# Reordered DMA issue, waits ahead of bulk loads, and a last pass in pairs of blocks, in a fused scan and feed-forward kernel

**Profile.** The page is one execution under the profiler, slowest core; times in us unless marked ns, Lnnn a source line. Parts: engine busy times, 40 slices in busy tenths (PEclk is TensorE's granted clock), DMA queues, the critical chain, the costliest instruction groups (busy, mean ns, idle before and its releaser), DMA issues.

```text
span 2655.0 us, 48911 instructions
## 1 busy us (share of the span) xinstructions
PE 2483.1 (94%) x13442; PEld 2094.3 (79%) x13442; DVE 2207.0 (83%) x3740; ACT 2187.8 (82%) x4109; POOL 1998.0 (75%) x2185
## 2 busy tenths in 40 slices
PE   5668999999999999999999999999999999999987
PEld 4557888888888888888888888888888888887775
DVE  7999888897979889797988979889797988978631
ACT  4768889898988979798898988889898898988643
POOL 4777778787877877887787788778787887878622
PEclk8789999999999999999999999999999999999998
DMA  7532333332333333333233333324333333333232
GB/s 267 183 104 79 133 108 110 114 128 102 120 129 108 113 113 120 113 120 133 86 126 110 123 117 116 127 91 136 98 126 123 104 123 102 133 107 112 92 129 82
DMA packets 105502, 315.81 MB, mean 119 GB/s; under 512 B 11520, under 2 KB 28800, under 8 KB 104704
## 3 DMA queue, kind: packets, MB, share of 16 engines
q1 hardware_dynamic: 105152, 311.84, 34.4%
HBM read 294.49 MB, written 20.45 MB: 119 GB/s over the span
## 4 chain that ended last, share of the span: by engine, by line
PE 41%; DVE 23%; issue 15%; ACT 14%; POOL 5%; DVEq 1%; ACTq 0%; DMA 0%; POOLq 0%; SPq 0%
PE bank L1027 24%; DVE h L1290 13%; PE ysum L1060 7%; ACT decay L840 4%; POOL drive L626 3%; PE bank L966 3%; PE bank L1014 3%; ACT L692 2%; DVE raw_a L1241 2%; DVE bank L1174 1%; DVE bank L1203 1%; PE bank L1040 1%; PE bank L991 1%; PE bank L952 1%; PE bank L940 1%
## 5 line engine op out<-in xcount | busy, mean ns | idle before, releaser
L1290 DVE TENSOR_TENSOR_SCAN h<-decay,state,drive 128x256 f32<-128x256 f32 x2048 | 1378.9, 731 | 197.6 <-ACT decay L840 170.9
L626 POOL TENSOR_TENSOR drive<-b_all,du 128x512 f32<-128x512 f32 x1024 | 1307.4, 1288 | 275.6 <-DVE h L1290 273.1
L840 ACT ACTIVATE decay<-delta,a_neg 128x256 f32<-128x256 f32 x2048 | 876.1, 467 | 153.7 <-DVE h L1290 120.9
L1060 PE MATMUL ysum<-ident,h 128*128 128x128 f32 x4096 | 534.3, 277 | 75.7 <-DVE h L1290 59.5
L1060 PEld LDWEIGHTS ysum<-ident,h 128*128 128x128 f32 x4096 | 477.6, 143 | 137.9 <-DVE h L1290 71.9
L1027 PE MATMUL bank<-b_hi,ring 128*128 128x512 f32 x1024 | 413.9, 404 | 18.6 <-POOL b_lo L586 9.4
L586 POOL TENSOR_TENSOR a_lo<-raw_a,a_hi 128x1024 fp32r<-128x1024 f32 x128 | 305.2, 2386 | 155.5 <-ACT a_hi L812 140.0
L1027 PE MATMUL bank<-a_hi,ring 128*128 128x512 f32 x1024 | 407.4, 398 | 10.7 <-DVE u L1174 9.8
L1027 PE MATMUL bank<-b_lo,ring 128*128 128x512 f32 x1024 | 402.6, 393 | 0.0
L1027 PE MATMUL bank<-a_lo,ring 128*128 128x512 f32 x1024 | 400.2, 391 | 0.0
L1014 PE MATMUL bank<-fx,ring 128*128 128x512 f32 x1024 | 285.5, 414 | 15.9 <-DVEq L1231 6.1
(11 more groups left out here) (99 smaller groups left out, 3339.5 us busy)
## 6 DMA issues: line engine op xcount, KB each, us to landing
ring<-w_scratch SPq DMA_DIRECT2D x320, 512.0 KB, 3.2
b_all<-b_scratch SPq DMA_DIRECT2D x128, 512.0 KB, 5.1
ring<-w_scratch SPq DMA_DIRECT2D x64, 256.0 KB, 2.7
stage<-in_w_ffn SPq DMA_DIRECT2D x20, 512.0 KB, 9.7
w_scratch<-in_w_ffn SPq DMA_DIRECT2D x20, 512.0 KB, 10.7
xT<-in_x_t SPq DMA_DIRECT2D x32, 256.0 KB, 2.7
x_tok<-in_x SPq DMA_DIRECT2D x32, 256.0 KB, 5.1
xr_old<-xr_new SPq DMA_DIRECT2D x16, 512.0 KB, 4.2
```

The source lines that it names most:

```text
L626: nc.gpsimd.tensor_tensor(drive[:, j % PAIRS], b_all[:, st:st + 2, :], du[:, g:g + 1, :].broadcast_to([P, 2, T]), ALU.mult).then_inc(drive ...
L840: nc.scalar.activation(decay[decay_slot(t)][:, k], delta[:, g, :], ACT.Exp, scale=a_neg[:, g, st:st + 1]).then_inc(decay_done, 1)
L1060: mm = nc.tensor.matmul(ysum[:, g % 2, c, :], h[:, i % HS, k, c * P:(c + 1) * P], ident[:], start=(i % 8 == 0 and k == 0 and c == 0), stop ...
L1290: nc.vector.tensor_tensor_scan(h[:, i % HS, 2 * second + k, :], decay[decay_slot(t)][:, k], drive[:, j % PAIRS, k, :], state[:, b, g, st:s ...
```

**Timings so far.**

- median of 3 runs: 2653.44 us (2652.9 to 2657.75)
- profiled execution: its time / its span: 2656.75 us / 2655.0 us
- busy share: PE, DVE, ACT, POOL: 94%, 83%, 82%, 75%
- mean granted clock of TensorE: 0.977
- chain that ended last, by engine: PE 41%, DVE 23%, issue 15%, ACT 14%, POOL 5%
- costliest groups: scan on DVE 1378.9 us, `drive` on POOL 1307.4 us, `decay` on ACT 876.1 us
- HBM traffic: 119 GB/s over the span

**Computes.**

```python
def attn(x):                                   # 512 channels, 16 states
    xh, z = split(x @ W_in + b_in)
    xh = silu(depthwise_conv4(xh) + conv_b)
    B = (xh @ W_x + b_x)[..., 16:]             # one row of tokens for each state
    delta = softplus(xh @ W_dt + b_dt)
    h[t] = exp(delta[t] * A) * h[t-1] + delta[t] * B[t] * xh[t]
    y = (h.sum(states) + xh * D) * silu(z)
    return y @ W_out + b_out
def ffn(x):                                    # ternary weights, 1024 hidden
    h = silu(x @ w1.T * w1_s) * (x @ w2.T * w2_s)
    h = gelu(h @ h1.T * h1_s)
    h = gelu(h @ h2.T * h2_s)
    return h @ w3.T * w3_s
x = layernorm(x + attn(x))
x = layernorm(x + ffn(x))
```

**Change tried.**

- SyncE's program: the loads of B's rows for the second sequence stand earlier (34, 32, 36 become 27, 28, 30), ahead of refills 1 and 3; refill 1 stands at 92 for 90, refills 12 and 13 at 128 for 122 and refill 14 at 129 for 127, behind the loads of B's rows for the first sequence; the load of x transposed stands one half step later.
- In the first periods, the loads of weights for the test and the copies to scratch wait until GpSimd has made as many `drive` tiles as the half step at which they stand.
- ScalarE begins the softplus of the first sequence's groups 0 and 1 (`SP_IN`) at -9 for -6, which puts it ahead of its evacuation of B (`B`, -9).
- In the last tile alone, Gelu of the second layer's last four blocks and their rounding go by pairs; VectorE makes the low part of the last pair in place of GpSimd; and VectorE applies the last norm to the second sequence while ScalarE applies it to the first, each sequence with a store of its own.

```diff
@@ -49,7 +49,7 @@
     ("A", 7): 89, ("V", 7): 98, ("H1", 7): 114, ("H2", 7): 136,
 }
 ACT_AT = {
-    ("XH", 0, 0): -27, ("YSUM", 0, 0): 20, ("Z", 0, 0): 9, ("SP_IN", 0, 0): -6,
+    ("XH", 0, 0): -27, ("YSUM", 0, 0): 20, ("Z", 0, 0): 9, ("SP_IN", 0, 0): -9,
     ("SP_OUT", 0, 0): -5, ("XH", 0, 1): -26, ("YSUM", 0, 1): 34, ("Z", 0, 1): -5, ("SP_IN", 0, 1): 3,
     ("SP_OUT", 0, 1): 3, ("B", 0): -9, ("ROOT", 0): 40, ("NORM", 0): 58, ("FX", 0): 63,
     ("XH", 1, 0): 12, ("YSUM", 1, 0): 52, ("Z", 1, 0): 29, ("SP_IN", 1, 0): 26, ("SP_OUT", 1, 0): 27,
@@ -83,13 +83,13 @@
     ("SCALE", 0): 53, ("SCALE", 1): 77, "SCALE2": 163,
 }
 SP_AT = {
-    ("LOAD_XT", 0): -36, ("LOAD_XT", 1): 5, ("STORE_B", 0): -8, ("LOAD_B", 0, 0): -6, ("LOAD_B", 0, 1): -4, ("LOAD_B", 0, 2): -2,
+    ("LOAD_XT", 0): -35, ("LOAD_XT", 1): 5, ("STORE_B", 0): -8, ("LOAD_B", 0, 0): -6, ("LOAD_B", 0, 1): -4, ("LOAD_B", 0, 2): -2,
     ("LOAD_B", 0, 3): 0,
-    ("LOAD_X", 0): -40, ("STORE_B", 1): 26, ("LOAD_B", 1, 0): 26, ("LOAD_B", 1, 1): 34, ("LOAD_B", 1, 2): 32,
-    ("LOAD_B", 1, 3): 36, ("LOAD_X", 1): 0, "MOVE_X1": 111, "STORE": 167, ("REFILL", 0): 81, ("REFILL", 1): 90,
+    ("LOAD_X", 0): -40, ("STORE_B", 1): 26, ("LOAD_B", 1, 0): 26, ("LOAD_B", 1, 1): 27, ("LOAD_B", 1, 2): 28,
+    ("LOAD_B", 1, 3): 30, ("LOAD_X", 1): 0, "MOVE_X1": 111, "STORE": 167, ("REFILL", 0): 81, ("REFILL", 1): 92,
     ("REFILL", 2): 86, ("REFILL", 3): 99, ("REFILL", 4): 104, ("REFILL", 5): 104, ("REFILL", 6): 104,
     ("REFILL", 7): 105, ("REFILL", 8): 106, ("REFILL", 9): 108, ("REFILL", 10): 113, ("REFILL", 11): 115,
-    ("REFILL", 12): 122, ("REFILL", 13): 122, ("REFILL", 14): 127, ("REFILL", 15): 131, ("REFILL", 16): 135,
+    ("REFILL", 12): 128, ("REFILL", 13): 128, ("REFILL", 14): 129, ("REFILL", 15): 131, ("REFILL", 16): 135,
     ("REFILL", 17): 136, ("REFILL", 18): 137, ("REFILL", 19): 137, ("REFILL", 20): 140, ("REFILL", 21): 142,
     ("REFILL", 22): 143, ("REFILL", 23): 146,
 }
@@ -369,6 +369,8 @@
         rs_link2 = sem("rs_link2")
         rs_ready2 = sem("rs_ready2")
         o_ready = sem("o_ready")
+        low_last = sem("low_last")
+        o_last = sem("o_last")
         o_stored = sem("o_stored")
         sp_passed = sem("sp_passed")
         pool_passed = sem("pool_passed")
@@ -433,6 +435,9 @@
 
         def is_first(n):
             return isinstance(n, int) and n <= 0
+
+        def is_last(e):
+            return isinstance(e, int) and e == LAST
 
         @block.sync
         def _(sp):
@@ -528,9 +533,11 @@
                         sp.dma_start(xr_old[:], xr_new[:]).then_inc(x1_moved, 16)
                     e = due(p, t, SP_AT["STORE"])
                     if e is not None:
-                        sp.wait_ge(o_ready, 2 * TB * e + 2 * TB)
+                        sp.wait_ge(o_ready, 2 * TB * e + (TB if is_last(e) else 2 * TB))
                         sp.sem_inc(sp_passed, 1)
                         for b in range(2):
+                            if is_last(e) and b == 1:
+                                sp.wait_ge(o_last, TB)
                             sp.dma_start(out[b, bass.ds(e * T, T), :].rearrange("(c p) d -> p c d", p=P),
                                          xr_old[:, b]).then_inc(o_stored, 16)
                     for c in range(CHUNKS):
@@ -544,11 +551,14 @@
 
                     for i in reload(p, t):
                         sp.wait_ge(bits_put, i + 1)
+
+                        sp.wait_ge(drive_done, RELOAD_AT[i])
                         load_piece(i + STAGES)
                     if isinstance(p, int):
                         if PERIOD * p + t == LATE_AT:
                             load_late()
                         if PERIOD * p + t in COPY_AT:
+                            sp.wait_ge(drive_done, PERIOD * p + t)
                             copy_chunk(COPY_AT.index(PERIOD * p + t))
                         if PERIOD * p + t == RING_AT:
                             sp.wait_ge(w_copied, 16 * CHUNKS)
@@ -581,6 +591,8 @@
                                         ).then_inc(du_done, 1)
 
             def low_part(e, layer, k):
+                if is_last(e) and layer == 2 and k == KH // 2 - 1:
+                    return
                 lo, raw, hi = (b_lo, raw_b, b_hi) if layer == 1 else (a_lo, raw_a, a_hi)
                 pool.wait_ge(high[layer], KH * e + 2 * k + 2)
                 nc.gpsimd.tensor_tensor(lo[:, 2 * k:2 * k + 2, :], raw[:, 2 * k:2 * k + 2, :],
@@ -799,15 +811,37 @@
 
             def curve(e, layer, k):
                 raw = raw_b if layer == 1 else raw_a
+                if ends_in_pairs(e, layer, k):
+                    curve_pairs(e)
+                    return
                 part = CURVED[k]
                 wait_all_freed(act, e, [(f"H{layer}", o) for o in part])
                 part = raw[:, part[0]:part[-1] + 1, :]
                 nc.scalar.activation(part, part, ACT.Gelu).then_inc(curved[layer - 1], 1)
                 away[0] = True
 
+            def ends_in_pairs(e, layer, k):
+                return is_last(e) and layer == 2 and k == len(CURVED) - 1
+
+            def curve_pairs(e):
+
+                o0 = CURVED[-1][0]
+                for k in range(2):
+                    part = range(o0 + 2 * k, o0 + 2 * k + 2)
+                    wait_all_freed(act, e, [("H2", o) for o in part])
+                    both = raw_a[:, part[0]:part[0] + 2, :]
+                    nc.scalar.activation(both, both, ACT.Gelu).then_inc(curved[1], 1)
+                    act.wait_ge(curved[1], len(CURVED) * e + len(CURVED) + k)
+                    for o in part:
+                        nc.scalar.copy(a_hi[:, o, :], raw_a[:, o, :]).then_inc(high[2], 1)
+                act.preload_act_table_set(EXP_LN)
+                away[0] = False
+
             def curved_high(e, layer, o):
                 raw, hi = (raw_b, b_hi) if layer == 1 else (raw_a, a_hi)
                 k = [o in part for part in CURVED].index(True)
+                if ends_in_pairs(e, layer, k):
+                    return
                 act.wait_ge(curved[layer - 1], len(CURVED) * e + k + 1)
                 nc.scalar.copy(hi[:, o, :], raw[:, o, :]).then_inc(high[layer], 1)
 
@@ -822,7 +856,7 @@
 
             def apply_norm2(e):
                 act.wait_ge(rs_ready2, e + 1)
-                for c in range(2 * TB):
+                for c in range(TB if is_last(e) else 2 * TB):
                     part = xr_old[:, c // TB, c % TB]
                     nc.scalar.activation(part, part, ACT.Identity, bias=rs2[:, 4, c:c + 1],
                                          scale=rs2[:, 3, c:c + 1]).then_inc(o_ready, 1)
@@ -1030,7 +1064,10 @@
 
                 def out_part(e, j):
                     dst = [claim(e, ("W3", t)) if j == 0 else bank[BANK["W3", t]] for t in range(2)]
-                    pe.wait_ge(low[2], KH * e + 2 * j + 2)
+                    if is_last(e) and j == 3:
+                        pe.wait_ge(low_last, 1)
+                    else:
+                        pe.wait_ge(low[2], KH * e + 2 * j + 2)
                     wt = weights(e, CHUNKS - 4 + j)
                     for t in range(2):
                         for c in range(TB):
@@ -1253,6 +1290,10 @@
                     dve.wait_ge(late_in, 48)
                     dve.sem_inc(dve_passed, 1)
                 dve.wait_ge(x1_moved, 16 * e + 16)
+                if is_last(e):
+                    dve.wait_ge(high[2], KH * e + KH)
+                    nc.vector.tensor_tensor(a_lo[:, KH - 2:, :], raw_a[:, KH - 2:, :], a_hi[:, KH - 2:, :].bitcast(F32),
+                                            ALU.subtract).then_inc(low_last, 1)
                 for t in range(2):
                     src = wait_full(dve, e, ("W3", t))[:].rearrange("p (c d) -> p c d", c=TB)
                     nc.vector.tensor_tensor(src, src, s3[:].rearrange("p (o d) -> p o d", o=1)
@@ -1331,6 +1372,11 @@
                         make_flag()
 
             for_periods(dve, period)
+
+            dve.wait_ge(rs_ready2, LAST + 1)
+            for c in range(TB):
+                nc.vector.tensor_scalar(xr_old[:, 1, c], xr_old[:, 1, c], rs2[:, 3, TB + c:TB + c + 1],
+                                        rs2[:, 4, TB + c:TB + c + 1], ALU.mult, ALU.add).then_inc(o_last, 1)
 
 
 _OUT = ((2, 4096, 256), "float32")
```

**Predicted.** TensorE was taken to bound the steady state, closely followed by the loop of scan, decay and drive. Tail 5.5 plus softplus 5 made 10.5 us, of which 9 were kept: 2644.5 us, range 2632 to 2652.

**After the run.** Run time stayed within half a per cent, down by 0.42%.

The changed kernel takes 2644.78 us (median of 6 runs, 2638.93 to 2646.59) against 2654.49 us (6 runs, 2652.61 to 2657.75) before: ratio 0.9958, 95% interval 0.9945 to 0.9971. The profiled execution has a span of 2643.6 us, before 2655.0 us.

The account below looks back on a forecast made before the run.

Parts of the forecast that it names:

- the two terms: Whole kernel: 5.5 us at the end of the last tile plus 5 us from the earlier softplus, 10.5 us.
- the tail: End of the last tile, a single chain: 0.95 + 1.15 + 2.4 + 0.98 = 5.5 us saved.
- The other, 5 us in the periods: Earlier softplus fills ScalarE's wait for B's product: about a quarter of 1.3 us over sixteen periods, 5 us.
- a quarter of a 1.3 us wait: ScalarE's wait for B's product each period: only about a quarter counted, since ScalarE does not end the period.
- GpSimd waits for B's rows only once, for 0.3 us: Over the whole span GpSimd's idle time ended on B's load once; bringing B's rows forward frees almost nothing.
- the way to a slower kernel: Softplus ahead of B and later refills each hold TensorE 0.8 us a period: 2661 us; slower by over 0.2%: 0.07.
- The saving of half the last products: Last products, 5.59 us: half runs earlier, second pair's part waits about 0.4 us, so 2.4 us saved.
- the first three terms of the forecast: Last tile: Gelu by pairs 0.95 us, low part on VectorE 1.15, half the last products earlier 2.4.
- The waits ahead of bulk loads: First periods: the paced bulk loads were put at zero gain.

**Why the total was right and its parts were not.**

**The time.** The forecast was 2644.5 us, faster, and 2644.8 us were measured. That the two agree within 0.3 us is luck. Of the two terms the tail holds within about 1 us. The other, 5 us in the periods, has its size only as the remainder of a gain of 11 us and a loss that was not foreseen.

**The main cause.** Two things make the kernel faster by 9.7 us, and a third takes part of it back. First, ScalarE does the softplus of the first sequence earlier, where it used to stand 1.3 us a period for B's product, and no longer between two decays that the scan waits for: with that one table entry changed and nothing else the kernel took 2642.5 us against 2653.5, and each period in the loop was 0.89 us shorter. In the changed kernel 0.37 us of it is left, because three refills are sent late. Second, the last pass is 5.4 us shorter from its first output product to the end (18.7 us for 24.1), 1.1 us of it by a clock that fell in the execution before; alone it took 2649.95 us against 2653.51.

**The earlier softplus: right mechanism, wrong size.** It was booked as a quarter of a 1.3 us wait, 0.33 us a period, because ScalarE does not end the period on average. At that point it does: the trace before has a scan that waits 1.20 us for a decay, behind four softplus operations. Moved, they shorten the way from half step 44 to half step 60 of a period by 0.52 us, until `drive` becomes the later input, and the way across the turn of the loop by another 0.37, where VectorE's pause at the loop's branch is that much shorter. So 0.89 us a period, 9.8 us over the eleven turns of the loop and 11 us in the kernel's time. The busy shares could not tell this; the releaser of the one scan did.

**SyncE's order: not zero but a loss.** It was argued that GpSimd waits for B's rows only once, for 0.3 us, so nothing moves. That the loads of B's rows gain nothing was right as far as the runs show: all of SyncE's new order alone cost 24 us, three refills of it alone 26, so the rest moves nothing beyond the noise. It is these refills, 12, 13 and 14, that cost time: sent together from 2.1 us before VectorE branches back to the head of the loop (before, one refill was sent 0.5 us ahead of it), those three entries alone made the kernel 26 us slower (2679.2 us), with VectorE standing 5 to 6.8 us at most turns for nothing that the profile shows as a release. Put back in the changed kernel, they gave 2640.4 us, ratio 0.9938 to before, where the changed kernel has 0.9958, and 0.78 us a period for 0.37: theirs is most of what the softplus's 0.89 us lost. The forecast had named the softplus ahead of B and the late refills as the way to a slower kernel, 13 us by TensorE's waits. The softplus did the reverse, and the size was half of what the refills cost alone. TensorE did stand longer (46.8 us for 22.6 in these periods), but its pause ends 3.5 us after VectorE's held scan has begun, at every turn: VectorE is the engine that was held first.

**Why the loss is small in the changed kernel.** With the softplus put back to its old place in the changed kernel it took 2676.6 us, and VectorE's stalls stood at ten of eleven turns; with it, one stall of 5.2 us is left, at 943 us. So the earlier softplus keeps most of the loss away. The traces show where: VectorE's pause between its branch and its next instruction is 3.89 us in the mean in the changed kernel and 5.34 us with the softplus put back. They also show what differs in time: VectorE comes to its branch 1.5 us after the first of the late refills is sent, and not 2.1. Why half a microsecond there decides over 1.5 us stays open.

**What the stall is.** It is the time between an engine's branch at the end of the loop and its next instruction. Every turn has it, in the kernel before as well: the mean is 3.85 us for VectorE and 3.67 us for ScalarE. With the three refills late and nothing else changed, VectorE's became 5.18 and ScalarE's 2.64 us. So no stall went from one engine to the other; with the time at which the refills are sent, one pause grew and the other shrank. The Trainium skill, page "Runtime: NRT & Kernel Launch", section "Instruction fetch mechanics", says that a taken branch to code outside the current window must fetch it by DMA before the engine goes on. The trace agrees in place, one pause at each of the eleven turns of the loop, and in time: at all 30 turns, in four kernels, where VectorE's scan waited for nothing that the profile shows as a release, it began 2.0 to 2.1 us after the last packet of the instruction queue (q14) had started. That the refills hold up just this fetch is not shown: in VectorE's pause other transfers took 74% of the DMA engines' time with SyncE's order alone, but 96% in the changed kernel, whose pause is shorter.

**The tail: right in its terms, a little large in size.** Forecast 5.5 us, found 5.4 in the trace, 4.4 of it without the fall of the clock, and 3.7 (1.3 to 6.1) in the time of the last pass alone. The terms are there: Gelu of a pair 1.06 us for 1.93, the low part 1.23 us on VectorE for 2.35 on GpSimd, two norms less on ScalarE, 1.0. The saving of half the last products was booked as 2.4 us. In the trace TensorE no longer waits there at all, so the earlier parts cover pair, rounding and low part, and it keeps its full granted clock, where before it fell to a mean of 0.70 behind a wait of 2.70 us. Together the stretch of last products shrank from 12.27 to 7.83 us, by 4.4 for the 4.5 that the first three terms of the forecast made. But the 5.59 us of products from which the forecast took half were read at that low clock; two kernels with the old last pass and the same wait ran them in 4.5 us at full clock, and against these the stretch shrank by 3.4 us.

**The waits ahead of bulk loads: about zero.** The first 64 half steps of the traces before and after agree within 0.2 us. They were not tried alone, and a small effect stays open: two kernels with the same program up to half step 122, the changed one and the one with its refills back, differ by 1.9 us between half steps 64 and 96, so single executions do not resolve less. The times leave little: the softplus alone gained 11.0 us and the last pass alone 3.7, the changed kernel with the three refills back 16.9 us against its own runs of the kernel before, and the 2.2 us between lie within the intervals.

**What to carry to other kernels.**

Where two loops feed each other, look up the releaser of single instructions at one place of the period before weighing a wait by the share of its engine: a filler of 1.4 us between two producers of the bound chain costs time even on an engine that is 82% busy. Bulk transfers that no consumer waits for can still cost, by their time: here three that were gathered at the turn of a loop cost 26 us. And when the parts of a change touch the same few microseconds, time each part alone and each part left out, since here one entry was worth 11 us alone and 29 us beside another.

**What the runs showed of the hardware.**

At each turn of this hardware loop VectorE took 3.7 to 4.1 us from its branch to its next instruction in the kernel before, and how long depended on when SyncE sends transfers of 512 KB: with three refills moved by two to six half steps it was 3.9 to 6.3 us, while ScalarE's pause at its own branch went from 3.67 to 2.64 us in the mean. At the end, a wait of 2.70 us of TensorE was followed by a stretch at a mean grant of 0.70 and 0.69 of its 2.4 GHz in two executions and by full clock in two others with the same last pass; without the wait the same products ran at 1.00 in all four.
